# First phase: row statistics, weight split and transposes put in another order

**Profile.** One profiled execution on the slowest core, in us unless ns is written; L12 is line 12 of the kernel. 1 busy time (PEld: TensorE's weight loads), 2 busy tenths in 40 slices (PEclk: granted clock), 3 DMA queues, 4 the chain that ended last, 5 costly groups with the idle time before them and its releaser, 6 DMA issues.

```text
span 1844.6 us, 27801 instructions
## 1 busy us (share of the span) xinstructions
PE 1813.8 (98%) x9672; PEld 1652.0 (90%) x9672; DVE 1112.2 (60%) x2498; ACT 667.2 (36%) x1372; POOL 608.1 (33%) x427
## 2 busy tenths in 40 slices
PE   6999999999999999999999999999999999999998
PEld 5999999999888888889999998899999999999986
DVE  5631275566433333347666668877778777787755
ACT  4211210112322222231101114666666566565634
POOL 2224522126222222202222233444435344453514
PEclk9999999999999999999999999999999999999999
DMA  4112342235533333323222333332323333233223
GB/s 127 57 57 80 128 128 85 93 117 180 175 122 123 123 122 122 106 68 122 102 102 90 106 124 120 108 98 74 109 76 93 87 91 103 66 104 86 73 74 110
DMA packets 138531, 190.72 MB, mean 103 GB/s; under 512 B 42704, under 2 KB 109392, under 8 KB 137536
## 3 DMA queue, kind: packets, MB, share of 16 engines
q1 hardware_dynamic: 138432, 189.45, 33.2%
HBM read 142.49 MB, written 46.92 MB: 103 GB/s over the span
## 4 chain that ended last, share of the span: by engine, by line
PE 83%; DVE 2%; POOL 1%; issue 1%; DMA 1%; ACT 1%; SPq 0%; DVEq 0%; ACTq 0%; POOLq 0%
PE bank L195 76%; PE bank L1854 4%; PE bank L101 1%; PE bank L2124 1%; PE bank L181 1%; PE bank L2137 1%; DVE e_scores L1607 1%; POOL shared_operand_low L314 1%; DMA aw_weights_then_ctx_rows<-in_wk 0%; DVE e_scores L1587 0%; POOL w_rest_low L756 0%; PE bank L1249 0%; PE bank L1246 0%; PE bank L2107 0%; DVE e_p_t_low L1794 0%
## 5 line engine op out<-in xcount | busy, mean ns | idle before, releaser
L195 PE MATMUL bank<-shared_operand_high,w_first_high 128*128 128x448 f32 (+1 forms) x768 | 280.5, 365 | 5.4 <-POOL w_first_low L486 2.7
L195 PE MATMUL bank<-shared_operand_high,w_first_low 128*128 128x448 f32 (+1 forms) x768 | 279.7, 364 | 0.0
L195 PE MATMUL bank<-shared_operand_low,w_first_high 128*128 128x448 f32 (+1 forms) x768 | 279.6, 364 | 0.0
L1598 ACT ACTIVATE e_scores<-e_scores,e_nmax 112x375 f32<-112x375 f32 x256 | 155.6, 615 | 122.0 <-DVE e_nmax L1591 116.5
L314 POOL TENSOR_TENSOR shared_operand_low<-ctx_raw,shared_operand_high 128x768 fp32r<-128x768 f32 x64 | 119.2, 1875 | 198.4 <-ACT shared_operand_high L310 198.4
L195 PEld LDWEIGHTS bank<-shared_operand_high,w_first_high 128*128 128x128 f32 x768 | 145.3, 189 | 17.9 <-POOL w_first_low L486 3.0
L195 PEld LDWEIGHTS bank<-shared_operand_high,w_first_low 128*128 128x128 f32 x768 | 145.2, 189 | 11.9
L195 PEld LDWEIGHTS bank<-shared_operand_low,w_first_high 128*128 128x128 f32 x768 | 145.3, 189 | 11.7
L1388 POOL TENSOR_TENSOR w_first_low<-aw_weights_then_ctx_rows,w_first_high 128x1024 fp32r<-128x1024 f32 x30 | 71.9, 2396 | 224.1 <-ACT w_first_high L1370 224.1
L1587 DVE CUSTOM_DVE_ANT_0 e_scores<-bank,e_mask_then_layer_ffn 112x375 f32<-112x375 f32 x256 | 139.8, 546 | 9.6 <-PE bank L195 0.4
L1568 POOL TENSOR_TENSOR e_v_low<-e_raw_v,e_v_high 128x384 fp32r<-128x384 f32 x64 | 65.2, 1019 | 228.4 <-ACT e_v_high L1557 228.4
(11 more groups left out here) (249 smaller groups left out, 4465.5 us busy)
## 6 DMA issues: line engine op xcount, KB each, us to landing
ctx_raw<-in_ctx_t SPq DMA_DIRECT2D x64, 384.0 KB, 3.9
e_raw_wo<-in_wo SPq DMA_DIRECT2D x32, 512.0 KB, 4.8
aw_weights_then_ctx_rows<-in_wq SPq DMA_DIRECT2D x30, 512.0 KB, 3.6
q_rotated<-q_rotated_then_x_rows SPq DMA_DIRECT2D x64, 224.0 KB, 1.9
e_raw_q<-q_rotated SPq DMA_DIRECT2D x64, 224.0 KB, 2.8
v_rows<-v_out SPq DMA_DIRECT2D x48, 256.0 KB, 2.4
e_raw_v<-v_rows SPq DMA_DIRECT2D x64, 192.0 KB, 3.4
k_rotated<-k_rotated_sb SPq DMA_DIRECT2D x64, 188.0 KB, 1.9
```

What stands on the lines that cost most here:

```text
L195: mm = pe.matmul(out, stationary[a], moving[b], start=(first and i == 0), stop=(last and i == 2))
L1598: act.activation(self.s_buf[:, t, h, 0:KEYS], self.s_buf[:, t, h, 0:KEYS], ACT.Exp, bias=self.nm[:, t, h:h + 1], accum_out=self.total[:, t ...
```

**Timings so far.**

| what | value |
|---|---|
| time, median of 3 runs | 1845.01 us (1844.8 to 1845.16) |
| the profiled execution: its own time, its span | 1846.37 us, 1844.6 us |
| busy share of PE, DVE, ACT, POOL | 98%, 60%, 36%, 33% |
| share of PE in the chain that ended last | 83% |
| first matmul of the first unit, with a releaser named | 21.85 us after the span's start |

**Reference program.**

```python
x = x + _L0_xattn_ref(_layernorm(x, axis=-1), ctx_4096, L0_xattn_Wq, L0_xattn_bq, L0_xattn_Wk, L0_xattn_bk)
...
def _layernorm(x, axis=-1, eps=1e-05):
    m = jnp.mean(x, axis=axis, keepdims=True)
    v = jnp.var(x, axis=axis, keepdims=True)
    return (x - m) / jnp.sqrt(v + eps)
...
    Q = jnp.einsum('btx,dx->btd', text, Wq) + bq
    K = jnp.einsum('bpx,dx->bpd', features, Wk) + bk
```

**Modification.** VectorE takes the moments of rows 0 to 3 first, then the low parts of these rows, then the moments of rows 4 to 7, then their low parts. ScalarE no longer splits the high part of weight tile 0; GpSimd does, with a copy behind the `rstd` and `shift` of row 3, and GpSimd takes `rstd` and `shift` of rows 4 and 5 between the low parts of weight tiles 0 and 1. TensorE takes the transposes of rows 4 and 5 inside the first unit (ahead of its channels 4 and 6) and those of rows 6 and 7 inside the second (ahead of its channels 0 and 2), not behind these units. A unit waits for the last row's low part in two halves, ahead of channel 0 and of channel 4. TensorE's first wait is for the identity matrix alone; the two weight tiles are requested ahead of the two bias vectors.

```diff
@@ -347,10 +347,10 @@
         dots = sb("q_dot_terms", [P, TOK])
         ones = sb("b_ones", [P, P])
 
-        consts = sem("b_consts")
+        consts, ident_in = sem("b_consts"), sem("b_ident_in")
         x_in = [sem(f"b_x_in{i}") for i in range(XS)]
         s1 = NormSems(sem, "ln1")
-        shift, negated, shifted = sb("ln1_shift", [SEQ, 2]), sem("ln1_negated"), sem("ln1_shifted")
+        shift, shifted = sb("ln1_shift", [SEQ, 2]), sem("ln1_shifted")
         xn_low = sem("b_xn_low")
         w_in = [sem(f"b_w_in{i}") for i in range(2)]
         w_high = sem("b_w_high")
@@ -359,7 +359,7 @@
         q_high = sem("b_q_high")
         q_done = sem("b_q_done")
         dotted = sem("b_dotted")
-        ones_set, half_set = sem("b_ones_set"), sem("b_half_set")
+        half_set = sem("b_half_set")
         qb_acc = sem("b_qb_acc")
         c_in = [sem(f"b_c_in{i}") for i in range(2)]
         c_high, c_low = sem("b_c_high"), sem("b_c_low")
@@ -381,13 +381,13 @@
 
             load_x(0)
             load_x(1)
-            sp.dma_start(k.ident[:, :], k.ident_in).then_inc(consts, 16)
+            sp.dma_start(k.ident[:, :], k.ident_in).then_inc(ident_in, 16)
             load_x(2)
             load_x(3)
+            load_w(k.wq0_t, 0, 0, 0)
+            load_w(k.wq0_t, 1, 1, 1)
             sp.dma_start(bq_sb[:, :], k.bq).then_inc(consts, 16)
             sp.dma_start(bk_sb[:, :], k.bk).then_inc(consts, 16)
-            load_w(k.wq0_t, 0, 0, 0)
-            load_w(k.wq0_t, 1, 1, 1)
             for n in range(XS, BATCH):
                 load_x(n)
             with sp.Fori(1, CH // 2) as i:
@@ -438,22 +438,21 @@
             rows_high(0)
             apply(2)
             rows_high(1)
-            weight_high(0, 0, 4)
             apply(3)
             rows_high(2)
+            rows_high(3)
             weight_high(0, 1, 4)
-            rows_high(3)
-            apply(QUAD)
-            apply(QUAD + 1)
-            act.wait_ge(consts, 48)
+            apply(4)
+            apply(5)
+            rows_high(4)
+            apply(6)
+            rows_high(5)
+            apply(7)
+            rows_high(6)
+            rows_high(7)
+            act.wait_ge(consts, 32)
             query_high(0, 0, *FIRST[0])
-            rows_high(QUAD)
-            apply(QUAD + 2)
-            rows_high(QUAD + 1)
-            apply(QUAD + 3)
             query_high(1, 0, *FIRST[1])
-            rows_high(QUAD + 2)
-            rows_high(QUAD + 3)
             query_high(2, 0, *FIRST[2])
             weight_high(1, 0, 7)
             query_high(3, 0, *FIRST[3])
@@ -478,6 +477,7 @@
         @block.gpsimd
         def _(pool):
             pool.sem_inc(w_low, 2)
+            pool.sem_inc(w_high, 1)
             pool.memset(k.minus_half[:, :], -0.5).then_inc(half_set, 1)
             pool.wait_ge(half_set, 1)
 
@@ -486,18 +486,28 @@
                 pool.tensor_tensor(k.w_first[1][:, slot], raw[:, slot], f32(k.w_first[0][:, slot]),
                                    ALU.subtract).then_inc(w_low, 1)
 
-            for n in range(BATCH):
+            def rstd_and_shift(n):
                 if n >= 2:
                     pool.wait_ge(s1.normed, n - 1)
-                norm_rstd(pool, s1, ln, n, n % 2, k.minus_half[:, :])
                 t = n % 2
-                pool.wait_ge(negated, n + 1)
+                pool.wait_ge(s1.moments, 5 * n + 5)
+                pool.tensor_tensor(ln.rstd[:, t:t + 1], ln.ve[:, t:t + 1], k.minus_half[:, :],
+                                   ALU.pow).then_inc(s1.rstd, 1)
                 pool.wait_ge(s1.rstd, n + 1)
                 pool.tensor_tensor(shift[:, t:t + 1], ln.neg[:, t:t + 1], ln.rstd[:, t:t + 1],
                                    ALU.mult).then_inc(shifted, 1)
-                if n == 3:
-                    weight_low(0, 0)
-                    weight_low(0, 1)
+
+            for n in range(QUAD):
+                rstd_and_shift(n)
+            pool.wait_ge(w_in[0], 16)
+            pool.tensor_copy(k.w_first[0][:, 0], raw[:, 0]).then_inc(half_set, 1)
+            pool.wait_ge(half_set, 2)
+            weight_low(0, 0)
+            rstd_and_shift(QUAD)
+            rstd_and_shift(QUAD + 1)
+            weight_low(0, 1)
+            rstd_and_shift(QUAD + 2)
+            rstd_and_shift(QUAD + 3)
             with pool.Fori(1, CH - 1) as i:
                 for slot in range(2):
                     weight_low(i, slot)
@@ -512,16 +522,24 @@
         def _(dve):
             dve.sem_inc(q_done, 4)
             dve.sem_inc(xn_low, 4)
-            dve.memset(ones[:, :], 1.0).then_inc(ones_set, 1)
+            dve.memset(ones[:, :], 1.0).then_inc(dotted, 1)
             dve.memset(dots[:, :], 0.0).then_inc(dotted, 1)
 
-            def moments(n):
-                dve.wait_ge(x_in[n % XS], 16 * (n // XS) + 16)
+            def stats(n):
                 if n >= 2:
                     dve.wait_ge(shifted, n - 1)
-                norm_moments(dve, s1, ln, n, n % 2, x_rows[:, n % XS, :], k.passed)
+                dve.wait_ge(x_in[n % XS], 16 * (n // XS) + 16)
+                for h in range(2):
+                    dve.bn_stats(ln.stats[:, n % 2, h, :], x_rows[:, n % XS, h * 512:(h + 1) * 512]).then_inc(
+                        s1.moments, 1)
+
+            def aggregate(n):
                 t = n % 2
-                dve.tensor_scalar(ln.neg[:, t:t + 1], ln.mv[:, t, 0:1], -1.0, None, ALU.mult).then_inc(negated, 1)
+                dve.wait_ge(s1.moments, 5 * n + 2)
+                dve.bn_aggr(ln.mv[:, t, :], ln.stats[:, t]).then_inc(s1.moments, 1)
+                dve.wait_ge(s1.moments, 5 * n + 3)
+                dve.tensor_scalar(ln.ve[:, t:t + 1], ln.mv[:, t, 1:2], EPS, None, ALU.add).then_inc(s1.moments, 1)
+                dve.tensor_scalar(ln.neg[:, t:t + 1], ln.mv[:, t, 0:1], -1.0, None, ALU.mult).then_inc(s1.moments, 1)
 
             def rows_low(n):
                 for j in range(2):
@@ -531,19 +549,16 @@
                                       bank[4 + 2 * (n % 2) + j][:, 0:HALF].rearrange("p (c t) -> p c t", c=4),
                                       f32(xn[0][:, 4 * j:4 * j + 4, at]), ALU.subtract).then_inc(xn_low, 1)
 
-            for n in range(3):
-                moments(n)
+            for n in range(QUAD):
+                stats(n)
+                aggregate(n)
             rows_low(0)
-            moments(3)
-            rows_low(1)
-            rows_low(2)
-            moments(4)
-            rows_low(3)
-            moments(5)
-            moments(6)
-            rows_low(4)
-            moments(7)
-            for n in range(5, BATCH):
+            for n in range(1, QUAD):
+                rows_low(n)
+            for n in range(QUAD, BATCH):
+                stats(n)
+                aggregate(n)
+            for n in range(QUAD, BATCH):
                 rows_low(n)
 
             def query_low(unit, i, t, h):
@@ -558,7 +573,7 @@
                 for part in range(2):
                     if part == 1:
                         dve.wait_ge(q_done, unit + 5)
-                    dve.wait_ge(dotted, 2 * unit + part + 1)
+                    dve.wait_ge(dotted, 2 * unit + part + 2)
                     dve.scalar_tensor_tensor(
                         out=dots[:, cols].unsqueeze(1), in0=f32(qt[part][at]),
                         scalar=bk_sb[:, bass.ds(2 * i + t, 1)], in1=dots[:, cols].unsqueeze(1),
@@ -581,19 +596,21 @@
         @block.tensor
         def _(pe):
             pe.sem_inc(acc, 4)
-            pe.wait_ge(consts, 48)
+            pe.wait_ge(ident_in, 16)
 
             def turn(n):
                 pe.wait_ge(xn_low, 2 * n + 2)
                 norm_turn(pe, s1, ln, n, n % 2, bank[4 + 2 * (n % 2):6 + 2 * (n % 2)], k.ident)
 
-            def half_tile(unit, t, h, moving, early=False):
+            def half_tile(unit, t, h, moving, early=False, beside=None):
 
 
                 pe.wait_ge(q_done, unit + (2 if (t, h) == (0, 1) else 1))
                 for c in range(CH):
                     if early and c == CH - 1:
                         pe.wait_ge(q_done, 4 + 2 * CH - 1 + h)
+                    if beside:
+                        beside(c)
                     mm = split_product(pe, bank[2 * t + h][:, 0:HALF], [p[:, t, c, :] for p in w],
                                        [p[:, c, h * HALF:(h + 1) * HALF] for p in moving],
                                        c == 0, c == CH - 1)
@@ -608,21 +625,27 @@
 
             for n in range(QUAD):
                 turn(n)
+            def rows_beside(unit, h):
+
+                def beside(c):
+                    if c % 4 == 0:
+                        pe.wait_ge(xn_low, 4 + (1 + h) * BATCH - 1 + c // 4)
+                    if (unit, c) in TURNS:
+                        turn(TURNS[unit, c])
+
+                return beside
+
+            TURNS = {(0, 4): QUAD, (0, 6): QUAD + 1, (1, 0): QUAD + 2, (1, 2): QUAD + 3}
             for unit, (t, h) in enumerate(FIRST):
                 pe.wait_ge(w_low, t + 3)
```

(9 more changed lines are left out.)

**Forecast.** TensorE, 98% busy, was taken to bound the kernel, with gains only in the first 45 us. The terms 3.6 + 3.3 - 0.8 = 6.1 us gave 1839 us, range 1836.5 to 1842 us.

**After the run.** The edit hardly moved the run time (-0.43%).

The changed kernel takes 1837.11 us (median of 6 runs, 1835.67 to 1838.36) against 1844.85 us (1843.93 to 1845.16), a ratio of 0.9957 with a 95% interval of 0.9947 to 0.9967: 7.7 us faster. The profiled execution took 1838.36 us, its span is 1836.5 us against 1844.6 us, 8.1 us less. Single executions of one kernel lie some microseconds apart (the kernel before ranged from 1837.8 to 1847.8 us over 25 executions on another chip), so a difference of under 1 us between medians is not taken as one here.

What follows compares the result with a forecast made beforehand.

Steps and rivals of the forecast that it cites:

- two places: First 45 us on TensorE: first unit starting 3.6 us earlier, and idle plus low clock around the third unit, 3.3 us.
- the mechanism named for the other: Ahead of the third unit: transposes inside the units let rows 4 to 7 be split during the second unit; 3.3 us.
- The start was forecast 3.6 us earlier: First unit on TensorE: starts near 18.2 us instead of 21.85 us, as row 3's moments and normalisation come earlier.
- Two inputs of the first product: Ahead of the first unit: row 3's first low half near 18 us, GpSimd's weight subtraction done about 17.9 us.
- a wait for two inputs that end together: Before the first unit, unchanged kernel: weight's low part and row 3's low parts (21.76 us) both end together.
- The gap and the low clock ahead of the third unit: TensorE around the third unit: 2.01 us idle and 1.3 us lost to 0.83 clock both go, 3.3 us.
- new waits: Inside the units: row 6 normalised near 27.7 us where TensorE wants it near 27 us; 0.8 us charged.
- The strongest way to a slower kernel: First two units: late rows 4 to 7 hold each up 5 us, low clock stays; about 1850 us, slower chance 0.03.

**Why the prediction was right, and where it was off.**

The kernel before took 1844.85 us, 1839 us was forecast (1836.5 to 1842), and 1837.11 us was measured. Sign and range held. Of its two places one was mis-sized, and it misread what the first product waited for; the mechanism named for the other is not needed in the changed kernel.

**Main cause: the first product starts 4.6 us earlier, because row 3 is finished earlier, and VectorE's order is the largest part of that.** Nothing can be multiplied before rows 0 to 3 are normalised, transposed and split. The forecast said that row 3 was late because of its place in VectorE's order, and this step held. Before the change row 3's moments stood behind row 0's low parts, and its low parts behind row 4's moments. The first product started at 21.85 us before and at 17.23 us after. With VectorE's old order alone put back it started at 20.39 us, and the kernel took 1839.94 us, 2.8 us more than the changed one. Behind the first 45 us TensorE stands still for only about 10 us in all, so the earlier start reaches the end of the kernel nearly whole: the lead is 7.6 us at the end of the third unit of 24 matmuls and 7.95 us at 800 us.

**The start was forecast 3.6 us earlier; it came 4.6 us earlier.** Two inputs of the first product were both put near 18 us, and both were put too late. Row 3's first low half came just before 17.23 us, as the row was normalised at 13.49 and not near 14 us, and its transposes ended at 13.30 + 3.30 = 16.60 and not near 17 us. The weight's low part came at 16.56 and not near 17.9 us: GpSimd's copy, estimated at 2 us, took 1.04 us, about the same as ScalarE's 1.06 us for this tile. What ended the wait was row 3. The Trainium skill's GPSIMD Engine Reference, section 4.1, says that elementwise work with two inputs is about twice as slow there as on VectorE, but that with one input it runs at roughly line rate. The trace agrees for the copy. For two inputs the nearest rows are 2.36 us on GpSimd for 128x1024 and 0.62 us on VectorE for 128x448; scaled up to 1024, an estimate, the latter is 1.4 us, which makes GpSimd some 1.7 times slower.

**The weight was not what held up the first product before the change either.** The prediction read the wait as one for two inputs that end together, the weight's low part, which the profile names, and row 3's, at 20.61 + 1.15 = 21.76 us. But the first product uses tile 0, whose low part was ready at 15.95 + 2.36 = 18.31 us. The subtraction that the profile names is that of tile 1, which the second unit needs, and it ended at 21.51 us:

```profile
19.16 2.35 POOL L486 TENSOR_TENSOR w_first_low<-aw_weights_then_ctx_rows,w_first_high 128x1024 fp32r<-128x1024 f32 x1 [0.85 <-ACT w_first_high L412]
```

So the first product waited for row 3 alone, and moving the weight's high part to GpSimd pays because it clears ScalarE's way for row 3, not because the weight was late. With the high part back on ScalarE the kernel took 1838.50 us, 1.4 us more; the first product started at 18.97 us (0.55 us of that by later input), though the weight's low part was ready at 15.42 + 2.36 = 17.78 us.

**The gap and the low clock ahead of the third unit of 24 matmuls were forecast to go, for 3.3 us, less 0.8 us of new waits.** The trace of the changed kernel has them gone: 1.32 us up to the third unit and 1.67 us inside it, together 3.0 us for a forecast of 2.5 us, the new wait being 0.45 us and not 0.8 us. But the reason given, that the transposes of rows 4 to 7 stand inside the first two units, is not what the changed kernel depends on. With the transposes put back behind the units, it took 1837.35 us, 0.24 us more: TensorE then stands idle for 1.30 us, and its clock stays at full speed. Put alone into the kernel before, the same placing, with ScalarE's new order and the wait for row 7's low part in two halves, gave 2.9 us (1842.14 against 1845.03 us). The ways to the gain overlap, as the changed kernel loses nothing measurable when one of them is taken away. That the total came 1.7 us beyond the forecast's 6 us is the start's 1.0 us and 0.5 us here; a closer spacing of the matmuls (1.3 us) and waits of the later phases (0.9 us the other way), which the forecast did not have, nearly cancel.

**Why the gap is shorter with the transposes behind can be read from the traces.** Of the 2.01 us before, 0.2 us came from a query evacuation that ScalarE did ahead of the high parts: with it put back as well the gap was 1.52 and not 1.30 us. The other 0.5 us lies in waiting for both halves of row 7's low part: before, the four subtractions ended at 36.80 + 2.22 = 39.02 us and the unit started at 39.12 us, while with the new two-step wait they ended at 31.77 + 2.22 = 33.99 us and the unit had started at 33.61 us. This last part was read from the two traces and not tried alone: no run has the two-step wait without the rest, or the rest without it.

**What is not settled.** Why the clock fell behind the gap of 2.01 us in the kernel before, and not behind gaps of 1.30 and 1.52 us, is open: the longer gap also begins some 5 us later (37.1 against 32.3 and 32.1 us), and no run separates length from place. What TensorE's first wait was worth is open too: with it and the old DMA order put back the first product started 2.06 us later in the trace (0.65 us of it by later input), but the median, 1837.97 us against 1846.03 us for the kernel before on that chip, shows no loss. ScalarE now also splits row 3 ahead of weight tile 1, which was not tried alone. The strongest way to a slower kernel, transposes that hold up the units for 5 us each, did not come about: TensorE waited 0.45 us for them.

**What to carry to other kernels.**

When a kernel is bound by one engine from its first product on, work backwards from that product's last input: on each helper engine, do what this input needs before anything that serves a later one, and give side work, such as a weight's split, to an engine that is not in that chain. Two parts of a change can remove the same wait: take each part away from the changed kernel as well as adding it to the old one before a share of the gain is put down to it. When the profile puts a wait down to one engine, work out when each input that the instruction really needs was ready: here the named subtraction belonged to a tile that the first product does not use, and its own had been ready for 3.5 us.

**What the runs showed of the hardware.**

**The granted clock in the rows does not cover the beginning.** TensorE had done only transposes and stood idle before the first product. In the changed kernel its first matmuls of 128x448 take 0.57 us and start every 0.37 us, as at 1.2 GHz, while the stretch view gives a granted clock of 1.00 for 17.23 to 24 us. In the kernel with VectorE's old order they have the same 0.57 us, and the view gives 0.50, half of 2.4 GHz:

```profile
17.23:24.00 6.77, 6.76 (x26) 5.82 (x27) 6.56 (x18) 3.92 (x5) 3.31 (x5) 1.00 0.40 121
```

```profile
17.00:24.00 7.00, 4.89 (x17) 4.18 (x17) 6.79 (x18) 4.08 (x6) 3.61 (x6) 0.50 0.50 145
```

So the clock of a first stretch is better read from the matmuls' own durations. The Trainium skill's page "TensorE: Matmul & The Clock Gate", section "Seeing it yourself", warns that recorded clock events are not always reliable on this chip; these two rows agree. In seven of the eight traces the first 11 to 13 matmuls ran so, at 0.373 us each and not 0.203 us, which took TensorE about 2 us. In one, that of the kernel with transposes behind and ScalarE's old order, the first unit ran at full speed almost from its first matmul on, after the same transposes and a wait of 0.65 us (0.64 us in the changed kernel):

```profile
18.30 0.36 PE L195 MATMUL bank<-shared_operand_low,w_first_high 128*128 128x448 f32 x1
18.50 0.36 PE L195 MATMUL bank<-shared_operand_high,w_first_low 128*128 128x448 f32 x1
```

**Behind sixteen matmuls with one moving column the clock fell in some traces.** They take 1.64 us, and 0.66 us of idle time follows. In the changed kernel they start at 179.79 us and the clock is low behind them (0.64 in the stretch shown above). The same was seen in the four traces where they start between 179.85 and 181.84 us, and not in the three where they start at 183.02, 186.44 and 188.66 us. No run tells whether the one column, the idle time or the place in time decides. It took TensorE 1.7 us in the changed kernel and yet hardly moved its end, because a wait of 1.06 us that the kernel before has some 10 us later was gone: the lead was 8.87 us ahead of the low stretch and 8.82 us behind that wait and the next. What a low clock costs TensorE and what it costs the kernel are two numbers.

**The same matmuls have two spacings at full clock.** Timeline of the kernel before, and of the changed one:

```profile
46.29 0.37 PE L195 MATMUL bank<-shared_operand_high,w_first_high 128*128 128x448 f32 x1
46.50 0.37 PE L195 MATMUL bank<-shared_operand_low,w_first_high 128*128 128x448 f32 x1
46.70 0.37 PE L195 MATMUL bank<-shared_operand_high,w_first_low 128*128 128x448 f32 x1
46.91 0.37 PE L195 MATMUL bank<-shared_operand_high,w_first_high 128*128 128x448 f32 x1
```

```profile
35.01 0.36 PE L195 MATMUL bank<-shared_operand_high,w_first_high 128*128 128x448 f32 x1
35.21 0.37 PE L195 MATMUL bank<-shared_operand_low,w_first_high 128*128 128x448 f32 x1
35.42 0.36 PE L195 MATMUL bank<-shared_operand_high,w_first_low 128*128 128x448 f32 x1
35.62 0.36 PE L195 MATMUL bank<-shared_operand_high,w_first_high 128*128 128x448 f32 x1
```

Three steps take 0.62 us in one and 0.61 us in the other. Over the 24 or so matmuls of each 5 us of the first loop the mean is 0.2067 us before and 0.2027 us after, which over some 320 matmuls comes to 1.3 us. In the kernel before the spacing was 0.203 us ahead of the gap at 37 us and 0.207 us behind it; in the one with transposes behind and ScalarE's old order it changed from 0.202 to 0.207 us at 25 us, where TensorE had waited 0.47 us for a row. In the one with the transposes inside alone it changed from 0.203 to 0.207 us at 34 us, behind a wait of 0.32 us. In all three traces the level changed at a wait of TensorE, and it held until the next loop; but the wait of 0.45 us in the changed kernel and the gap of 1.30 us with the transposes behind left it at 0.203 us. No part of the change explains it, and its cause is open.
